# Graph attention on one core: the SP queue moves a graph's transposed pieces before it stores the former graph's output, and the pieces lie 576 floats apart instead of 544

## The chip, the cores and the metric

The kernel runs on one core of a Trainium2 chip. The metric is the device time of one execution in microseconds (us): the median of several runs. One execution was also recorded by the hardware profiler; its span, from the first to the last instruction, is what the traces below show.

## The reference, cut to what matters

32 graphs, each with 512 nodes of 512 features. For every graph:

```python
Q = x @ Wq
K = x @ Wk
V = x @ Wv
sc = einsum('bld,bmd->blm', Q, K) * scale
sc = where(adj == 0, -inf, sc)
w = softmax(sc, axis=-1)
out = einsum('blm,bmd->bld', w, V)
y = x + out @ Wo + bo
return layer_norm(y, gamma, beta)
```

All in float32.

## The kernel before, in words

The two weight products Wq·Wk and Wv·Wo are made once, ahead of the graphs (`m_qk`, `m_vo`), so a graph needs four products of 512x512x512: queries (`q_t` = x·m_qk), scores (`q_t`·x), values (`v` = x·m_vo) and attention (probabilities·`v`). Every float32 operand is held as a high and a low part (`_hi`, `_lo`), and every product is three matmuls (high·high, high·low, low·high) per block of 128: 48 matmuls of 128x512 a product, 192 a graph. ACT writes the high parts (line 298), DVE the low ones (line 390).

TensorE (PE) runs the graphs in one long stream: scores of graph b, queries of b+1, attention of b, values of b+1, and so on; lines 226 to 228 are the matmuls of scores, queries and values, lines 258 to 260 those of the attention. For the last graph, 31, the order is scores(31), values(31), attention(31).

In between stands the softmax, in four rows of blocks (i = 0 to 3, 128 nodes each). DVE adds the mask and takes the maximum (line 412), ACT takes the exponential and the row sum (line 310), and DVE transposes the 32x32 blocks inside `probs` into the tile `blocks` (line 432). What is transposed inside a block must still change partitions: 16 DMAs of 32 partitions by 513 floats (512 probabilities and the row sum) carry pieces of `blocks` into `p_t_lo` (function `move_blocks`, line 162). ACT then writes `p_t_hi` from each quarter of `p_t_lo` (`high_pt`, which waits for the four moves of that quarter), and DVE overwrites the quarter with its low part (`low_pt`). PE's attention for i = 0 to 3 waits for `p_t_lo` 1 to 4.

After the attention DVE takes the reciprocal of the row sums (line 441), scales, adds the residual (line 449) and gathers the layer norm's moments (lines 417, 420). POOL makes the deviation (lines 550 to 555), ACT normalises `y` (line 316), POOL multiplies by gamma (line 560) and adds beta (line 563); that raises `out_ready`. The last graph has its own ending, row by row (lines 528, 532, 578 to 584, and four stores at line 216).

Every DMA is issued by SP, one after another; a wait there holds everything behind it. A graph's list on that queue (function `graph` of the SP program) is: load the residual rows `x` of the next graph (line 166, waits for `resid_ready` and `y_ready`), load `x_t_raw` of the graph after it (line 153, waits for `xt_lo`), store the output of the former graph (line 172, waits for `out_ready` of that graph), move the 16 pieces (line 162, waits for `blocks_ready`, all four transposes), load the next adjacency (line 156, waits for `masked`). Graph 0 has no former graph to store, graph 30 no `x_t_raw` to load, and graph 31 only the store and the moves. `y` and `resid` have two buffers each; `p_t_lo`, `blocks`, `x_t_raw` and `adj_raw` one.

Both `p_t_lo` and `blocks` have four rows of `RUN_ROOM` floats in each partition, of which 513 are used.

Of the kernel before, what the change touches and what calls it, by code (L numbers as in the profile page):

```python
# [25 lines left out]
Q = 32  # L26
QUADS = P // Q
RUN = 512 + 1
RUN_ROOM = 512 + 32


def graph_attention(nc, xT, x, adj, wqT, wkT, wvT, wo, bo, gamma, beta, out):
# [10 lines left out]
    with ExitStack() as ctx:  # L43
        def sb(name, shape, dt=F32):
            return ctx.enter_context(nc.sbuf_tensor(name, shape, dt))
# [13 lines left out]

        p_t = sb("p_t_hi", [P, R, L], F32R), sb("p_t_lo", [P, R, RUN_ROOM], F32R)  # L60
        x_t_raw = sb("x_t_raw", [P, C, L])
# [4 lines left out]

        blocks = sb("blocks", [P, QUADS, RUN_ROOM])
        resid = [sb(f"resid{k}", [P, R, D]) for k in range(2)]
# [81 lines left out]
        @block.sync  # L150
        def _(sp):
            def load_xt(b):
                sp.dma_start(x_t_raw[:], xT[b]).then_inc(xt_loaded, 16)

            def load_adj(b):
                sp.dma_start(adj_raw[:], adj[b]).then_inc(adj_loaded, 16)

            def move_blocks(b):
                sp.wait_ge(blocks_ready, STEPS * b + STEPS)
                for a in range(QUADS):  # L160
                    for q in range(QUADS):
                        sp.dma_start(p_t[1][Q * q:Q * q + Q, a, :RUN].bitcast(F32),  # L162
                                     blocks[Q * a:Q * a + Q, q, :RUN]).then_inc(pt_moved[a], 16)

            def load_x(b, par):
                sp.dma_start(resid[par][:], x_rows[b]).then_inc(x_loaded, 16)

            def store(b, par, first=False):
                if not first:
                    sp.wait_ge(stored, 16 * b)  # L170
                sp.wait_ge(out_ready, STEPS * b + STEPS)
                sp.dma_start(out_rows[b], y[par][:]).then_inc(stored, 16)

            def graph(b, par, ahead=2, behind=True, second=False):
                if ahead >= 1:
                    sp.wait_ge(resid_ready, STEPS * b + STEPS)
                    if behind:
                        sp.wait_ge(y_ready, STEPS * b)
                    load_x(b + 1, 1 - par)
                if ahead >= 2:  # L180
                    sp.wait_ge(xt_lo, STEPS * b + 2 * STEPS)
                    load_xt(b + 2)
                if behind:
                    store(b - 1, 1 - par, first=second)
                move_blocks(b)
                if ahead >= 1:
                    sp.wait_ge(masked, STEPS * b + STEPS)
                    load_adj(b + 1)

            for k in range(2 * C):  # L190
                for w in (2 * (k // C), 2 * (k // C) + 1):
                    c = k % C
                    sp.dma_start(w_raw[w][:, c, :], w_src[w][P * c:P * c + P, :]).then_inc(w_loaded[k], 16)
            load_xt(0)
            for row, tile in ((gamma, gamma_bc), (beta, beta_bc), (bo, bo_bc)):
                sp.dma_start(tile[:], row.rearrange("(a d) -> a d", a=1).broadcast_to([P, D])).then_inc(ln_loaded, 16)
            load_adj(0)
            sp.wait_ge(xt_lo, STEPS)
            load_xt(1)
            sp.wait_ge(w_lo, 4 * C)  # L200
            load_x(0, 0)
            graph(0, 0, behind=False)
            graph(1, 1, second=True)
            with sp.Fori(2, B - 4, 2) as b:
                graph(b, 0)
                graph(b + 1, 1)
            graph(B - 4, 0)
            graph(B - 3, 1)
            graph(B - 2, 0, ahead=1)
            graph(B - 1, 1, ahead=0)  # L210
            for i in range(R):
                if i < R - 1:
                    sp.wait_ge(last_out, i + 1)
                else:
                    sp.wait_ge(last_chunk_out, 1)
                sp.dma_start(out_rows[B - 1][:, i, :], y[1][:, i, :]).then_inc(last_stored, 16)
            sp.wait_ge(stored, 16 * (B - 1))
            sp.wait_ge(last_stored, 16 * R)
# [405 lines left out]
```

## Time and profile before

| what | value |
|---|---|
| time, median of 3 runs | 1447.9 us (1447.41 to 1448.49) |
| time of the profiled execution | 1448.41 us |
| its span | 1446.6 us |
| PE busy | 1422.2 us, 98% |
| DVE, POOL, ACT busy | 772.1, 584.2, 494.6 us |
| granted TensorE clock, mean | 0.996 of full speed |
| DMA | 173.09 MB, the queue of SP busy 36.8% of 16 engines' span |

The profiled execution's time is 1.8 us over its span and 0.5 us over the median of the runs. A graph takes some 43.5 us in the middle of the program. In the rows further down an instruction has its start and its duration in us, the engine (SPq is SP issuing a DMA), the line, what it writes and reads, and in square brackets how long its engine stood idle before it and on whom it waited.

### The profile page before, as it was taken

The numbers are of one execution on the slowest core, as the hardware profiler recorded it, in microseconds if no ns is written. First come the engines' busy times: TensorE is split into PE (matmuls) and PEld (weight loads), VectorE is DVE, ScalarE is ACT, GpSimd is POOL, SyncE is SP. The second block draws the span as 40 slices with busy tenths as digits, with TensorE's granted clock in tenths as the row PEclk, the third lists the DMA queues.
The fourth block names the chain that finished last, engine by engine and source line by source line (L and its number), as shares of the span: only waits on it lengthen the run. The fifth ranks groups of instructions, "written<-read, shape, count | busy, mean of one in ns | idle before, by whom it ended". The sixth has DMA issues, their size and how long they took to land.

```text
span 1446.6 us, 17723 instructions
## 1 busy us (share of the span) xinstructions
PE 1422.2 (98%) x6240; PEld 1175.2 (81%) x6240; DVE 772.1 (53%) x1629; ACT 494.6 (34%) x920; POOL 584.2 (40%) x518
## 2 busy tenths in 40 slices
PE   8999999999999999999999999999999999999994
PEld 6888888888888888888888888888888888888883
DVE  5455554555554555554555544555545555545554
ACT  4333333333333333233333243333243333242331
POOL 1153335553335553345543345543345543345514
PEclk9999999999999999999999999999999999999998
DMA  6233424333433343433343333334343334343322
GB/s 254 75 129 117 145 88 129 116 132 116 131 101 120 122 136 116 120 112 115 124 136 119 110 123 112 124 126 131 98 134 109 123 118 143 90 142 102 102 59 88
DMA packets 70386, 173.09 MB, mean 120 GB/s; under 512 B 10592, under 2 KB 10592, under 8 KB 62176
## 3 DMA queue, kind: packets, MB, share of 16 engines
q1 hardware_dynamic: 70368, 172.86, 36.8%
q8 instruction: 10, 0.16, 0.0%
q14 instruction: 8, 0.07, 0.0%
HBM read 105.64 MB, written 33.55 MB: 96 GB/s over the span
## 4 chain that ended last, share of the span: by engine, by line
PE 94%; SPq 1%; DVE 1%; issue 1%; POOL 1%; DMA 1%; ACT 0%; POOLq 0%; DVEq 0%
PE bank L228 23%; PE bank L227 23%; PE bank L226 23%; PE bank L259 8%; PE bank L260 8%; PE bank L258 8%; SPq L162 1%; PE bank L269 1%; PE bank L270 1%; PE bank L271 1%; DMA adj_raw<-in_adj 0%; POOL y L560 0%; POOL y L563 0%; DVE y L449 0%; DVE stats L417 0%
## 5 line engine op out<-in xcount | busy, mean ns | idle before, releaser
L550 POOL TENSOR_TENSOR var_eps<-mean_var,eps 128x4 f32<-128x4 f32 x31 | 18.5, 598 | 763.8 <-DVE mean_var L420 763.8
L258 PE MATMUL bank<-v_hi,p_t_hi 128*128 128x512 f32 x512 | 200.1, 391 | 8.4 <-DVE p_t_lo L390 8.4
L260 PE MATMUL bank<-v_hi,p_t_lo 128*128 128x512 f32 x512 | 201.7, 394 | 0.0
L259 PE MATMUL bank<-v_lo,p_t_hi 128*128 128x512 f32 x512 | 201.5, 394 | 0.0
L316 ACT ACTIVATE y<-y,neg_mean_rstd,rstd 128x512 f32<-128x512 f32 x124 | 91.0, 805 | 317.3 <-POOL neg_mean_rstd L555 317.3
L226 PE MATMUL bank<-x_t_hi,m_qk_hi 128*128 128x512 f32 x512 | 199.2, 389 | 0.0
L227 PE MATMUL bank<-x_t_lo,m_qk_hi 128*128 128x512 f32 x512 | 199.2, 389 | 0.0
L228 PE MATMUL bank<-x_t_hi,m_qk_lo 128*128 128x512 f32 x512 | 199.2, 389 | 0.0
L226 PE MATMUL bank<-m_vo_hi,x_t_hi 128*128 128x512 f32 x512 | 199.2, 389 | 0.0
L227 PE MATMUL bank<-m_vo_lo,x_t_hi 128*128 128x512 f32 x512 | 199.2, 389 | 0.0
L226 PE MATMUL bank<-x_t_hi,q_t_hi 128*128 128x512 f32 x512 | 199.2, 389 | 0.0
L227 PE MATMUL bank<-x_t_lo,q_t_hi 128*128 128x512 f32 x512 | 199.2, 389 | 0.0
L228 PE MATMUL bank<-x_t_hi,q_t_lo 128*128 128x512 f32 x512 | 199.2, 389 | 0.0
L228 PE MATMUL bank<-m_vo_hi,x_t_lo 128*128 128x512 f32 x512 | 199.2, 389 | 0.0
L310 ACT ACTIVATE probs<-bank,neg_max 128x512 f32<-128x512 f32 x128 | 88.4, 690 | 285.5 <-DVE neg_max L412 285.5
L412 DVE CUSTOM_DVE_ANT_0 bank<-bank,adj_raw 128x512 f32<-128x512 f32 x128 | 89.0, 695 | 168.1 <-issue 168.1
L546 POOL TENSOR_TENSOR resid<-resid,bo_bc 128x512 f32<-128x512 f32 x128 | 162.5, 1306 | 36.0 <-DMA resid<-in_x 36.0
L560 POOL TENSOR_TENSOR y<-y,gamma_bc 128x512 f32<-128x512 f32 x124 | 156.6, 1297 | 35.7 <-ACT y L316 35.7
L390 DVE TENSOR_TENSOR q_t_lo<-bank,q_t_hi 128x512 fp32r<-128x512 f32 x128 | 88.3, 689 | 135.2 <-ACT q_t_hi L298 135.2
L390 DVE TENSOR_TENSOR v_lo<-bank,v_hi 128x512 fp32r<-128x512 f32 x128 | 82.8, 686 | 143.7 <-ACT v_hi L298 143.7
L563 POOL TENSOR_TENSOR y<-y,beta_bc 128x512 f32<-128x512 f32 x124 | 156.2, 1294 | 0.0
L390 DVE TENSOR_TENSOR p_t_lo<-p_t_lo,p_t_hi 128x512 fp32r<-128x512 f32 x128 | 88.6, 693 | 119.6 <-ACT p_t_hi L298 119.2
(67 smaller groups left out, 2125.0 us busy)
## 6 DMA issues: line engine op xcount, KB each, us to landing
p_t_lo<-blocks SPq DMA_DIRECT2D x512, 64.1 KB, 2.0
x_t_raw<-in_xT SPq DMA_DIRECT2D x32, 1024.0 KB, 4.8
adj_raw<-in_adj SPq DMA_DIRECT2D x32, 1024.0 KB, 5.0
resid<-in_x SPq DMA_DIRECT2D x32, 1024.0 KB, 5.3
out_y<-y SPq DMA_DIRECT2D x31, 1024.0 KB, 4.4
resid<-in_wqT SPq DMA_DIRECT2D x4, 256.0 KB, 3.8
resid<-in_wkT SPq DMA_DIRECT2D x4, 256.0 KB, 4.0
y<-in_wvT SPq DMA_DIRECT2D x4, 256.0 KB, 5.6
```

The costliest lines, as they stand in the source:

```text
L226: pe.matmul(bank[:], a_hi[:, c, a_cols], b_hi[:, c, :], start=(c == 0), stop=False)
L227: pe.matmul(bank[:], a_hi[:, c, a_cols], b_lo[:, c, :], start=False, stop=False)
L228: last = pe.matmul(bank[:], a_lo[:, c, a_cols], b_hi[:, c, :], start=False, stop=(c == C - 1))
L258: pe.matmul(half[i][:], p_hi[:, i, cols(j)], v_hi_part[:, j, :], start=(j == 0), stop=False)
L259: pe.matmul(half[i][:], p_hi[:, i, cols(j)], v_lo_part[:, j, :], start=False, stop=False)
L260: done = pe.matmul(half[i][:], p_lo[:, i, cols(j)], v_hi_part[:, j, :], start=False, stop=(j == R - 1))
L316: act.activation(y[par][:, i, :], y[par][:, i, :], ACT.Identity, bias=neg_mean_rstd[:, par, i:i + 1], scale=rstd[:, par, i:i + 1]).then_in ...
L390: dve.tensor_tensor(dst, src, high_part.bitcast(F32), ALU.subtract).then_inc(signal, 1)
L412: dve.tensor_tensor_reduce(half[i][:], half[i][:], mask_add[:, i, :], -SCALE, 3.0e38, ALU.add, ALU.min, neg_max[:, par, i:i + 1]).then_inc ...
L546: pool.tensor_tensor(resid[par][:, i, :], resid[par][:, i, :], bo_bc[:], ALU.add).then_inc(resid_ready, 1)
L560: pool.tensor_tensor(y[par][:, i, :], y[par][:, i, :], gamma_bc[:], ALU.mult).then_inc(scaled, 1)
L563: pool.tensor_tensor(y[par][:, i, :], y[par][:, i, :], beta_bc[:], ALU.add).then_inc(out_ready, 1)
```

## The change

The store of the former graph's output goes from ahead of the moves to the end of the graph's list on SP's queue, behind the load of the next adjacency. `RUN_ROOM` becomes 576, so the rows of `blocks` and of `p_t_lo` begin 2304 bytes apart instead of 2176; both tiles grow by 512 bytes in each partition, and the tiles that are allocated after them move up.

```diff
 RUN = 512 + 1
-RUN_ROOM = 512 + 32
+RUN_ROOM = 512 + 64
...
                 if ahead >= 2:
                     sp.wait_ge(xt_lo, STEPS * b + 2 * STEPS)
                     load_xt(b + 2)
-                if behind:
-                    store(b - 1, 1 - par, first=second)
                 move_blocks(b)
                 if ahead >= 1:
                     sp.wait_ge(masked, STEPS * b + STEPS)
                     load_adj(b + 1)
+                if behind:
+                    store(b - 1, 1 - par, first=second)
```

The other four engines have the same instructions in the same order as before. On SP, in the second of the two graphs that the loop's body holds (line 204; ISA and REGISTER_ALU rows are waits and their values), minus is before and plus is now:

```order
 L153 ISA
 L153 DMA x_t_raw<-in_xT 128x2048
+L162 DMA p_t_lo<-blocks 32x513 x16
+L156 DMA adj_raw<-in_adj 128x2048
 L170 REGISTER_ALU
 L172 ISA
 L172 DMA out_y<-y 128x4x512
-L162 DMA p_t_lo<-blocks 32x513 x16
-L156 DMA adj_raw<-in_adj 128x2048
 L204 REGISTER_ALU
```

The store, with its waits (lines 170 to 172), has gone behind the 16 moves and the adjacency.

The end of SP's program, graphs 30 and 31, before:

```order
L166 DMA resid<-in_x 128x4x512
L172 DMA out_y<-y 128x4x512
L162 DMA p_t_lo<-blocks 32x513 x16
L156 DMA adj_raw<-in_adj 128x2048
L172 DMA out_y<-y 128x4x512
L162 DMA p_t_lo<-blocks 32x513 x16
L216 DMA out_y<-y 128x512 x4
```

The same stretch now:

```order
L166 DMA resid<-in_x 128x4x512
L162 DMA p_t_lo<-blocks 32x513 x16
L156 DMA adj_raw<-in_adj 128x2048
L172 DMA out_y<-y 128x4x512
L162 DMA p_t_lo<-blocks 32x513 x16
L172 DMA out_y<-y 128x4x512
L216 DMA out_y<-y 128x512 x4
```

Store(29) now stands behind the adjacency of graph 31, and the 16 moves of graph 31 ahead of store(30).

## Rows read from the trace of the kernel before

**Rows 1.** The page, part 1: busy time and share of the span.

```profile
PE 1422.2 (98%) x6240; PEld 1175.2 (81%) x6240; DVE 772.1 (53%) x1629; ACT 494.6 (34%) x920; POOL 584.2 (40%) x518
```

**Rows 2.** Waits of PE, whole span, the longest: us in total, times, longest us.

```profile
PE bank L258 <- DVE p_t_lo L390: 8.4, 1, 8.4
```

**Rows 3.** Waits of the SP queue, whole span, same columns.

```profile
SPq L178 <- DVE y L449: 279.9, 30, 9.6
SPq L162 <- DVE blocks L432: 225.1, 31, 9.1
```

**Rows 4.** Timeline of SP, the last 90 us: start, duration, instruction.

```profile
1374.42 10.02 SPq L162 DMA_DIRECT2D p_t_lo<-blocks  x16
1384.48 0.58 SPq L156 DMA_DIRECT2D adj_raw<-in_adj  x1
1417.25 0.39 SPq L172 DMA_DIRECT2D out_y<-y  x1
1417.69 11.42 SPq L162 DMA_DIRECT2D p_t_lo<-blocks  x16
```

**Rows 5.** The chain that ended last, from 1400 us: start, us, what.

```profile
1412.22 4.97 POOL y L563 x4
...
1419.64 0.96 SPq L162
```

**Rows 6.** Timeline of DVE, the last 90 us.

```profile
1373.68 0.71 DVE L432 STREAM_TRANSPOSE blocks<-probs 128x512 f32<-128x512 f32 x1 [0.28 <-ACT probs L310]
...
1389.64 1.23 DVE L399 TENSOR_SCALAR adj_raw<-adj_raw 128x2048 f32<-128x2048 int32 x1 [2.35 <-DMA adj_raw<-in_adj]
...
1404.83 0.69 DVE L412 CUSTOM_DVE_ANT_0 bank<-bank,adj_raw 128x512 f32<-128x512 f32 x1 [1.40 <-issue]
...
1406.43 0.71 DVE L432 STREAM_TRANSPOSE blocks<-probs 128x512 f32<-128x512 f32 x1 [0.28 <-ACT probs L310]
...
1432.04 0.75 DVE L449 SCALAR_TENSOR_TENSOR y<-bank,row_inv,resid 128x512 f32<-128x512 f32 x1
...
1439.30 0.74 DVE L449 SCALAR_TENSOR_TENSOR y<-bank,row_inv,resid 128x512 f32<-128x512 f32 x1
```

**Rows 7.** Timeline of ACT, the last 90 us.

```profile
1385.93 0.63 ACT L298 ACTIVATE p_t_hi<-p_t_lo 128x512 fp32r<-128x512 f32 x1 [1.48 <-DMA p_t_lo<-blocks]
...
1412.98 0.60 ACT L298 ACTIVATE v_hi<-bank 128x512 fp32r<-128x512 f32 x1 [2.12 <-PE bank L228]
...
1430.55 0.63 ACT L298 ACTIVATE p_t_hi<-p_t_lo 128x512 fp32r<-128x512 f32 x1 [1.92 <-DMA p_t_lo<-blocks]
```

**Rows 8.** Timeline of PE around the end of values(31).

```profile
1415.04 0.39 PE L227 MATMUL bank<-m_vo_lo,x_t_hi 128*128 128x512 f32 x1
1415.27 0.39 PE L228 MATMUL bank<-m_vo_hi,x_t_lo 128*128 128x512 f32 x1
1424.10 0.79 PE L258 MATMUL bank<-v_hi,p_t_hi 128*128 128x512 f32 x1 [8.44 <-DVE p_t_lo L390]
```

**Rows 9.** Windows: engines' busy us, then PEclk, DMA share, GB/s.

```profile
720.50:730.00 9.50, 9.50 (x44) 7.87 (x43) 3.77 (x6) 3.96 (x7) 0.00 (x0) 1.00 0.40 97
1407.20:1417.20 10.00, 8.46 (x38) 6.67 (x36) 2.07 (x3) 3.69 (x6) 9.98 (x8) 1.00 0.00 0
1424.00:1427.20 3.20, 3.10 (x7) 2.48 (x8) 1.34 (x3) 0.63 (x1) 0.00 (x0) 0.50 0.43 103
```

**Rows 10.** Timeline of a graph in the middle: its first attention matmul, its last `p_t_lo`.

```profile
728.35 0.39 PE L258 MATMUL bank<-v_hi,p_t_hi 128*128 128x512 f32 x1
...
732.21 0.69 DVE L390 TENSOR_TENSOR p_t_lo<-p_t_lo,p_t_hi 128x512 fp32r<-128x512 f32 x1 [1.26 <-ACT p_t_hi L298]
```

**Rows 11.** DMA issues from 23.3 to 25 us: size, us from issue to landing.

```profile
x_t_raw<-in_xT SPq DMA_DIRECT2D x1, 1024.0 KB, 4.8
resid<-in_x SPq DMA_DIRECT2D x1, 1024.0 KB, 7.5
```

**Rows 12.** The page, part 6: the stores, median us to landing.

```profile
out_y<-y SPq DMA_DIRECT2D x31, 1024.0 KB, 4.4
```

## The prediction

> **What bounds the kernel now.** Read the busy shares first: PE is busy 98% of the span [rows 1]. So only the few microseconds in which PE idles, and what follows its last matmul, can be won; anything that newly stops PE in the 31 graphs before costs directly.
>
> Next the waits of PE: it waited for `p_t_lo` once in the whole run, 8.4 us long [rows 2]. The timeline of PE puts that wait at the end: values(31) issue their last matmul at 1415.27, attention(31) its first at 1424.10 [rows 8].
>
> Then the queue of SP. Its moves waited for `blocks_ready` 31 times out of 32 [rows 3]. There the queue had passed the store and stood waiting for the transposes, so the store delayed nothing. The one that did not wait is the last: in graph 31 the transposes end at 1406.43 + 0.71 = 1407.14 [rows 6], and the moves are issued from 1417.69 [rows 4]. Between them the queue stands at store(30), whose output POOL completes at 1412.22 + 4.97 = 1417.19 [rows 5]. The DMA engines move nothing in these ten microseconds [rows 9].
>
> What the end then hangs on is DVE: it makes four outputs, the first at 1432.04, the fourth at 1439.30, so 2.42 apart [rows 6]. The first needs the last quarter of `p_t_lo`, and that the last moves.
>
> **The order of the queue, middle graphs: 0.** Moves and adjacency no longer have the store ahead of them, but waited for the transposes anyway [rows 3], so they go when they went before. The store goes some 10 us of move issue (10.02 [rows 4]) later than its output is ready, so its own wait holds nothing. Behind it stands the next `x` load, which waits for DVE's outputs for 279.9 / 30 = 9.3 us a graph [rows 3]; issuing one store inside that time moves nothing. Its readers' rule is the `stored` wait of the graph after the next, a graph later. If the cover were gone, PE would be late by what is missing. The room: the fourth quarter's low part is done at 732.21 + 0.69 = 732.90, and PE wants it 36 matmuls of 0.23 [rows 8] after 728.35 [rows 10], at 736.6. That is 3.7 us, or 0.23 for each of 16 moves.
>
> **The adjacency ahead of a store: 0, at most 0.4.** In graph 30 the load of adjacency(31) goes out at 1384.48 [rows 4] and DVE waits 2.35 for it [rows 6]; now store(29) is right behind. The nearest row is two 1 MB loads issued within half a microsecond: the first landed in 4.8, the second in 7.5 [rows 11], so the one behind does not slow the one ahead, and I take 0.
>
> The Trainium skill, "DMA: Bandwidth & Descriptors", section "Issuing engines are not separate DMA queues", speaks against this: all transfers run on the same 16 DMA engines and interleave. By it the adjacency would land later by up to the store's own time.
>
> With the store's 4.4 [rows 12] as that upper price, DVE's chain to the transposes of graph 31 is 4.4 late. But ahead of the last mask DVE stands idle 1.40 for PE's scores [rows 6], as it does, within 0.25, ahead of the two before. These take up 4.0, and 0.4 is left: the sum would be 1436.4 instead of the 1436.0 below.
>
> **The order, last graph: -11.87.** First the start of the moves. In graph 30 the first move is issued 1374.42 - 1373.68 = 0.74 after the start of the last transpose [rows 4, 6]. For graph 31 that gives 1406.43 + 0.74 = 1407.17 instead of 1417.69: 10.52 earlier.
>
> Then their length. From the first move to the start of the fourth `p_t_hi` graph 30 takes 1385.93 - 1374.42 = 11.51, graph 31 1430.55 - 1417.69 = 12.86 [rows 4, 7], since there the first moves run into the store just issued. With the store behind them I take 11.51, so 1.35 more. The fourth `p_t_hi` starts at 1407.17 + 11.51 = 1418.68, sooner by 11.87.
>
> Is anything else late then? ACT first has to make `v_hi`(3), when PE ends values(31) at 1415.27 + 0.39 = 1415.66, and `p_t_hi` 1 to 3 in order after it: 1415.7 + 0.60 + 2 x 0.63 = 1417.6 [rows 7, 8], before 1418.68. DVE's first output comes 1432.04 - 1430.55 = 1.49 after the fourth `p_t_hi` [rows 6, 7]: 1420.17, and the fourth 7.26 later, 1427.43. PE, without its hole, starts attention(31) at 1415.50, gives the first output's bank at 1415.50 + 11 x 0.23 + 0.39 = 1418.4 and the fourth's at 1415.50 + 47 x 0.23 + 0.39 = 1426.7. Both are ahead of DVE, by 1.8 and 0.7. PE's `p_t_lo` 2 comes by about 1417.7, wanted at 1418.3; the others have more room. The clock also counts: after the hole PE ran at half (0.50 from 1424 to 1427.2 [rows 9], the 1.2 GHz level), in the stretches without one at 1.00, so attention(31) should run at 0.23 a matmul.
>
> All that follows the first output moves with it, the last four stores too. Store(30) goes out as the moves end, at about 1417.3 as before, lands in 4.4 and is waited for only at the end.
>
> **The pitch: 0.** Transfers: in a middle graph's moves the 16 DMA engines are busy 0.40 [rows 9] while moves leave every 10.02 / 16 = 0.63 [rows 4], so issuing sets the pace and a shorter piece gains nothing but on the last landing.
>
> The Trainium skill, same page, section "How a descriptor splits into AXI transactions", would have the change gain: a piece that does not begin on a multiple of 256 bytes also pays for the bytes before it. 2176 is 8.5 times 256, 2304 is 9 times, so every second piece would go from 69 beats to 65 (an estimate from that page).
>
> Six per cent of 0.40 x 0.63 = 0.25 us is 0.015, once: the sum stays the same to its first decimal. Costlier moves are bounded by the slowest regular row, 0.96 apart behind the store [rows 5]; that is a rival. DVE's transposes write with the new step: 0.71 now, other DVE operations of that size take 0.69 to 0.75 [rows 6, 10], so between -0.02 and +0.04 on the one transpose on the path. Addresses of later tiles: no row tells a price, taken as 0.
>
> **Sum.** 1448.41 (the profiled execution) - 11.87 = 1436.5; that execution stands 0.5 over the median of the runs, so 1436.0, or 0.8% faster.
>
> **The rivals.**
>
> 1. *Store(30) still meets the last moves.* It is issued within 0.2 us of the last one, whose landing is what DVE waits for. For it: it cost the first moves 1.35 before. Against it: now the moves are ahead, as in rows 11. Price 1.35 [rows 4, 7]: 1437.4.
>
> 2. *Only PE's hole is won.* If the outputs came to wait for PE, not for the pieces (attention(31) starting late on `v_lo`(3), or part of it at the half clock), the end would move with PE's start alone, by 8.44 [rows 8]: 1439.5. Against it: DVE's room of 0.7 to 1.8 above. For it: that room is small.
>
> 3. *The new pitch slows the moves, and the middle graphs pay: slower.* Place: 16 moves a graph. It decides from 0.63 + 0.23 = 0.86 between moves on. At 0.96 the fourth quarter comes 16 x 0.33 = 5.3 later, 3.7 of it covered, 1.6 a graph for 31 graphs, and 5.3 at the end: 1436.0 + 49.6 + 5.3 = 1491. Against it: DMA engines at 0.40 would have to take over twice as long for a piece.
>
> 4. *No change.* The end turns out bound by something that the queue does not set. Against it: in the chain of waits the move issue itself stands between POOL's output and ACT's `p_t_hi`. 1448.
>
> **How the numbers follow.** Forecast 0.70; rival 1 0.14, rival 2 0.09, rival 3 0.04, rival 4 0.03. Within 0.2% of 1447.9, about what a measurement can tell from no change, lies 1445.0 to 1450.8: the forecast and rivals 1 and 2 are faster (0.93), rival 4 the same (0.03), rival 3 slower (0.04). The range reaches up to rival 2 and a little over, 1439.8, and below the forecast by the spread of the runs (0.5) and as much again for prices of 0, 1434.8.
>
> **What would show it.** The first move of graph 31 at about 1407.2; the 8.4 us wait of PE gone from its waits; the first output of graph 31 near 1420.2 and its cadence still 2.42; the granted clock at 1.00 through attention(31); the waits of SP for `blocks_ready` 32 in number, those for `out_ready` nearly gone; middle graphs still some 43.5 us each with no PE wait. Wrong would be: PE waiting for `p_t_lo` in any graph before 31, moves further apart than 0.63, or a first output of graph 31 that waits for PE's matmuls.

## The result, and the profile after

| | before | changed |
|---|---|---|
| time, median | 1448.2 us (1447.41 to 1448.52, 4 runs) | 1433.51 us (1432.71 to 1434.08, 4 runs) |
| ratio, with its 95% interval | | 0.9899 (0.9882 to 0.9916) |
| profiled execution, span | 1448.41, 1446.6 | 1433.17, 1431.3 |

The change is faster by 14.7 us, 1.0%. Forecast was 1436.0 with a range from 1434.8: right in sign and in the place that it named, but 2.5 us too slow, and the time lies under the range.

The waits of PE after the change (us in total, times, longest):

```profile
PE bank L269 <- DVE x_t_lo L390: 6.2, 1, 6.2
```

The 8.4 us on `p_t_lo` [rows 2] are gone, and this list has no new wait in any graph; what is left is the first wait for the weights. The waits of SP after the change:

```profile
SPq L162 <- DVE blocks L432: 617.1, 32, 22.9
SPq L178 <- DVE y L449: 256.3, 30, 9.5
...
SPq L171 <- POOL y L563: 0.2, 1, 0.2
```

All 32 groups of moves now wait for the transposes (31 before [rows 3]), and the store hardly waits for its output any more. Then the end, first SP's timeline of the last graph:

```profile
1403.45 10.30 SPq L162 DMA_DIRECT2D p_t_lo<-blocks  x16
1414.04 0.39 SPq L172 DMA_DIRECT2D out_y<-y  x1
```

PE at the seam of values(31) and attention(31):

```profile
1411.55 0.40 PE L228 MATMUL bank<-m_vo_hi,x_t_lo 128*128 128x512 f32 x1
1411.79 0.39 PE L258 MATMUL bank<-v_hi,p_t_hi 128*128 128x512 f32 x1
```

ACT's fourth `p_t_hi`:

```profile
1415.21 0.63 ACT L298 ACTIVATE p_t_hi<-p_t_lo 128x512 fp32r<-128x512 f32 x1 [1.59 <-DMA p_t_lo<-blocks]
```

And DVE's last transpose, first output and fourth output:

```profile
1402.71 0.71 DVE L432 STREAM_TRANSPOSE blocks<-probs 128x512 f32<-128x512 f32 x1 [0.28 <-ACT probs L310]
...
1416.70 0.75 DVE L449 SCALAR_TENSOR_TENSOR y<-bank,row_inv,resid 128x512 f32<-128x512 f32 x1
...
1423.97 0.74 DVE L449 SCALAR_TENSOR_TENSOR y<-bank,row_inv,resid 128x512 f32<-128x512 f32 x1
```

The moves leave 1403.45 - 1402.71 = 0.74 after the start of the last transpose, as graph 30's did before [rows 4, 6]. PE goes from values to attention without a hole [rows 8], and the outputs come (1423.97 - 1416.70) / 3 = 2.42 apart. Counted from the last matmul of values(31), the first output came after 1432.04 - 1415.27 = 16.77 before [rows 6, 8], and after 1416.70 - 1411.55 = 5.15 now: the end is 11.62 shorter, where 11.87 were forecast.

But that seam itself comes 1415.27 - 1411.55 = 3.72 sooner, with no wait of PE between graph 0 and it in either trace. To find where, take PE's first attention matmul of graph 0 and of graph 30. Before:

```profile
73.95 0.39 PE L258 MATMUL bank<-v_hi,p_t_hi 128*128 128x512 f32 x1
...
1382.75 0.39 PE L258 MATMUL bank<-v_hi,p_t_hi 128*128 128x512 f32 x1
```

After:

```profile
73.54 0.39 PE L258 MATMUL bank<-v_hi,p_t_hi 128*128 128x512 f32 x1
...
1379.14 0.39 PE L258 MATMUL bank<-v_hi,p_t_hi 128*128 128x512 f32 x1
```

0.41 lies ahead of graph 0. Most of that is scatter of the start (in the other kernels below this point lies between 73.6 and 74.5). Thirty graphs take 1308.80 before and 1305.60 after: 43.627 and 43.520 a graph, 0.107 less each.

Where in a graph? The page, part 5 (mean ns of one in the second column behind the bar). Before:

```profile
L258 PE MATMUL bank<-v_hi,p_t_hi 128*128 128x512 f32 x512 | 200.1, 391 | 8.4 <-DVE p_t_lo L390 8.4
L260 PE MATMUL bank<-v_hi,p_t_lo 128*128 128x512 f32 x512 | 201.7, 394 | 0.0
L259 PE MATMUL bank<-v_lo,p_t_hi 128*128 128x512 f32 x512 | 201.5, 394 | 0.0
L226 PE MATMUL bank<-x_t_hi,m_qk_hi 128*128 128x512 f32 x512 | 199.2, 389 | 0.0
```

After:

```profile
L258 PE MATMUL bank<-v_hi,p_t_hi 128*128 128x512 f32 x512 | 199.3, 389 | 0.0
L259 PE MATMUL bank<-v_lo,p_t_hi 128*128 128x512 f32 x512 | 199.2, 389 | 0.0
L260 PE MATMUL bank<-v_hi,p_t_lo 128*128 128x512 f32 x512 | 199.2, 389 | 0.0
```

Before, the attention's matmuls were longer than all others of the same shape; after, all are alike. (2 ns of the 391 and some 1 ns of each 394 are the few matmuls of the last graph at half clock [rows 9].) The timeline of PE in the middle graph of rows 10, at its second row of blocks (i = 1), before the change:

```profile
731.30 0.40 PE L259 MATMUL bank<-v_lo,p_t_hi 128*128 128x512 f32 x1
731.53 0.40 PE L260 MATMUL bank<-v_hi,p_t_lo 128*128 128x512 f32 x1
731.77 0.39 PE L258 MATMUL bank<-v_hi,p_t_hi 128*128 128x512 f32 x1
731.99 0.40 PE L259 MATMUL bank<-v_lo,p_t_hi 128*128 128x512 f32 x1
732.23 0.40 PE L260 MATMUL bank<-v_hi,p_t_lo 128*128 128x512 f32 x1
```

Read the starts: 0.23 and 0.24 around every L260, the one that loads `p_t_lo` as weights, where others are 0.227 apart. Averaged over the graphs, every L260 of rows i = 1 and i = 3 costs 13 ns more, and none of rows 0 and 2: 4 x 13.3 = 53 ns a row, 107 ns a graph. Rows 1 and 3 are those that begin 128 bytes past a multiple of 256 from the start of the tile when rows are 2176 bytes apart.

The same shows once ahead of graph 0, where the two tiles of `p_t` hold the parts of a weight for the product that makes `m_vo`. From `--lines`, before and after:

```profile
L271 PE MATMUL bank<-q_t_hi,p_t_lo 128*128 128x512 f32 x16 | 6.3, 393 | 0.0
...
L271 PE MATMUL bank<-q_t_hi,p_t_lo 128*128 128x512 f32 x16 | 6.2, 389 | 0.0
```

Half of these 16 loads began 128 bytes off before, which by 13.3 ns each is 0.11 of the 0.41. They ran between 19 and 31 us, before the first move and the first store.

**Theory A**: PE reads a row more slowly when it begins off such a multiple, and the pitch of `p_t_lo` gave 3.4 us; the order gave 11.6. **Rival B**: the order gave all of it, since the store no longer runs beside the scores (the product ahead of graph 0, with no store yet, already speaks against it). **Rival C**: the pitch helped through `blocks`, whose pieces the DMAs read and DVE writes.

### The profile page after: what moved, and what is told of

It reads as the page before. It is cut to its first block, busy times and chain, and to the rows that moved or that the text cites. A ratio compares the mean times of both kernels' runs of the same rounds, so it can differ in the third digit from the quotient of the medians.

```text
span 1431.3 us, 17723 instructions
## 1 busy us (share of the span) xinstructions
PE 1416.9 (99%) x6240; PEld 1172.4 (82%) x6240; DVE 771.7 (54%) x1629; ACT 493.7 (34%) x920; POOL 584.7 (41%) x518
## 4 chain that ended last, share of the span: by engine, by line
PE 95%; DVE 1%; SPq 1%; issue 1%; DMA 1%; POOL 0%; ACT 0%; POOLq 0%; DVEq 0%; ACTq 0%
PE bank L227 23%; PE bank L226 23%; PE bank L228 23%; PE bank L259 8%; PE bank L258 8%; PE bank L260 8%; SPq L162 1%; PE bank L269 1%; PE bank L270 1%; PE bank L271 1%; DMA adj_raw<-in_adj 0%; DVE y L449 0%; DVE stats L417 0%; DVE blocks L432 0%; DMA resid<-in_wkT 0%
## 5 line engine op out<-in xcount | busy, mean ns | idle before, releaser
L259 PE MATMUL bank<-v_lo,p_t_hi 128*128 128x512 f32 x512 | 199.2, 389 | 0.0
L260 PE MATMUL bank<-v_hi,p_t_lo 128*128 128x512 f32 x512 | 199.2, 389 | 0.0
```

The source lines that it names most:

```text
L259: pe.matmul(half[i][:], p_hi[:, i, cols(j)], v_lo_part[:, j, :], start=False, stop=False)
L260: done = pe.matmul(half[i][:], p_lo[:, i, cols(j)], v_hi_part[:, j, :], start=False, stop=(j == R - 1))
```

## The experiments

**The two edits apart.** The order alone is the changed kernel with the old pitch:

```diff
-RUN_ROOM = 512 + 64
+RUN_ROOM = 512 + 32
```

> The new order of the queue with the old pitch of 544 floats. Theory A (the order gains only the end, 11.6 us by the two traces, and PE reads the rows of p_t_lo that begin off a multiple of 256 bytes more slowly, which costs 0.11 us in each graph): a graph stays at 43.63 us, L259 and L260 keep a mean above 389 ns, time 1448.2 - 11.6 = 1436.6. Rival B (the store, which no longer runs beside the scores, is what freed the attention's matmuls): a graph takes 43.52 us, L258 to L260 have 389 ns, time 1433.5.

Measured: 1436.71 us (5 runs), ratio to before 0.992 (0.9906 to 0.9933). Its PE rows on the page:

```profile
L260 PE MATMUL bank<-v_hi,p_t_lo 128*128 128x512 f32 x512 | 201.2, 393 | 0.0
L259 PE MATMUL bank<-v_lo,p_t_hi 128*128 128x512 f32 x512 | 201.0, 392 | 0.0
L258 PE MATMUL bank<-v_hi,p_t_hi 128*128 128x512 f32 x512 | 199.3, 389 | 0.0
```

A graph takes 43.63. The pitch alone is the kernel before with `RUN_ROOM = 512 + 64`:

> The new pitch of 576 floats with the old order. Theory A: a graph takes 43.52 us, L258 to L260 near 389 ns but for the last graph, PE's wait of 8 us at the end stays, time 1448.2 - 3.3 = 1444.9. Rival B: nothing moves, 43.63 us a graph, 1448.2.

Measured: 1444.98 us (10 runs), ratio 0.9976 (0.9967 to 0.9986), 43.52 a graph. PE's waits in this run:

```profile
PE bank L258 <- DVE p_t_lo L390: 8.4, 1, 8.4
PE bank L269 <- DVE x_t_lo L390: 6.3, 1, 6.3
```

So both hit theory A, and B falls. Against the runs of before beside them (median 1448.37, 14 runs) the order is worth 11.66 and the pitch 3.39. Together that is 15.05; the whole change gave 14.7 between medians that scatter by half a us each, so the edits add up. The 3.39 also agrees with the price of a graph: PE is on the path in 31 graphs (in graph 31 it is ahead of DVE), and the product ahead of graph 0 pays as much again, so 32 x 0.107 = 3.4.

**Which tile's pitch.** `p_t_lo` at 576 with `blocks` back at 544, and the reverse:

```diff
+BLOCK_ROOM = 512 + 32
...
-        blocks = sb("blocks", [P, QUADS, RUN_ROOM])
+        blocks = sb("blocks", [P, QUADS, BLOCK_ROOM])
```

> New order, p_t_lo at 576 floats, blocks back at 544. Theory A (PE as the reader of p_t_lo): as with the whole change, 43.52 us a graph, 1433.5. Rival C (the pitch helps through blocks, whose pieces the DMAs read and DVE writes): 43.63 us a graph, L259 and L260 above 389 ns, 1436.6.

```diff
+PIECE_ROOM = 512 + 32
...
-        p_t = sb("p_t_hi", [P, R, L], F32R), sb("p_t_lo", [P, R, RUN_ROOM], F32R)
+        p_t = sb("p_t_hi", [P, R, L], F32R), sb("p_t_lo", [P, R, PIECE_ROOM], F32R)
```

> New order, blocks at 576 floats, p_t_lo back at 544. Theory A: 43.63 us a graph, L259 and L260 above 389 ns, 1436.6. Rival C: 43.52 us a graph, 1433.5.

Measured: 1433.7 (4 runs) and 1436.73 (4 runs); 43.52 and 43.63 a graph. The pitch acts through `p_t_lo` alone, and that of `blocks` does nothing that can be measured (the 0.015 that the prediction priced for the pieces' transfers is too small for these runs to show). C falls.

**Where a row begins, or how far rows are apart.** Other pitches and starts of `p_t_lo` in the changed kernel, each with one line changed:

```diff
-        p_t = sb("p_t_hi", [P, R, L], F32R), sb("p_t_lo", [P, R, RUN_ROOM], F32R)
+        p_t = sb("p_t_hi", [P, R, L], F32R), sb("p_t_lo", [P, R, 512 + 16], F32R)
```

> The whole change, but p_t_lo at 528 floats (2112 bytes), so that its rows 1, 2 and 3 begin 64, 128 and 192 bytes past a multiple of 256. In the kernel before rows 1 and 3, both 128 past, cost 0.053 us each in every graph. Theory A1 (any start off a multiple of 256 costs the same): three rows, 0.16 us a graph, 43.68 us, time 1433.6 + 1.5 x 3.4 = 1438.7. Theory A2 (only a start 128 past does): one row, 43.57 us a graph, 1435.3. Theory A3 (the cost grows with the offset): rows 1 to 3 differ, 192 past costs most.

```diff
-        p_t = sb("p_t_hi", [P, R, L], F32R), sb("p_t_lo", [P, R, RUN_ROOM], F32R)
+        p_t = sb("p_t_hi", [P, R, L], F32R), sb("p_t_lo", [P, R, RUN_ROOM], F32R)[:, :, 32:]
```

> The whole change with its pitch of 576 floats, but the pieces lie 32 floats in, so all four rows of p_t_lo begin 128 bytes past a multiple of 256. Theory A (the start of a row counts): four rows, 0.213 us a graph, 43.73 us, time 1433.6 + 2 x 3.4 = 1440.4. Rival D (the distance between rows counts, not where they start): 43.52 us a graph, 1433.6.

```diff
-        p_t = sb("p_t_hi", [P, R, L], F32R), sb("p_t_lo", [P, R, RUN_ROOM], F32R)
+        p_t = sb("p_t_hi", [P, R, L], F32R), sb("p_t_lo", [P, R, 512 + 4], F32R)
```

> The whole change, but p_t_lo at 516 floats (2064 bytes), so rows 1, 2 and 3 begin 16, 32 and 48 bytes past a multiple of 256. A1: three rows, 43.68 us a graph, 1438.7. A2: nothing lost, 43.52 us a graph, 1433.6. A3: a loss smaller than with 528 floats, in between.

```diff
-        p_t = sb("p_t_hi", [P, R, L], F32R), sb("p_t_lo", [P, R, RUN_ROOM], F32R)
+        p_t = sb("p_t_hi", [P, R, L], F32R), sb("p_t_lo", [P, R, RUN_ROOM], F32R)[:, :, 4:]
```

> The whole change with its pitch of 576 floats, the pieces lying 4 floats in, so all four rows of p_t_lo begin 16 bytes past a multiple of 256. If a start 16 bytes past is free, as row 1 of the pitch of 516 floats suggests: 43.52 us a graph, 1433.6. If what made that row free was something else and any start off a multiple of 256 costs: 43.73 us a graph, 1440.3, as with 128 bytes.

Measured, with what each row of blocks takes over the 2.72 us of 12 unhindered matmuls (mean over the middle graphs):

| rows begin, bytes past a multiple of 256 | time, us | a graph, us | excess of rows 0 to 3, ns |
|---|---|---|---|
| 0, 64, 128, 192 (pitch 528) | 1438.63 | 43.69 | 0, 48, 67, 40 |
| 128 in all four | 1440.26 | 43.73 | 53, 53, 53, 53 |
| 0, 16, 32, 48 (pitch 516) | 1438.2 | 43.67 | 0, 0, 70, 56 |
| 16 in all four | 1432.95 | 43.52 | 0, 0, 0, 0 |

The run with all four rows 128 bytes off decides between the start and the distance: its rows lie 2304 apart as in the change, and every row pays. So the start counts (rival D falls), and the time follows the number of rows that begin off: two more rows of 53 ns than in the order alone, 1440.26 - 1436.71 = 3.55, for 2 x 53 ns x 32 (31 graphs and the product ahead of graph 0) = 3.4. Its matmuls:

```profile
L260 PE MATMUL bank<-v_hi,p_t_lo 128*128 128x512 f32 x512 | 203.2, 397 | 0.0
L259 PE MATMUL bank<-v_lo,p_t_hi 128*128 128x512 f32 x512 | 202.7, 396 | 0.0
L258 PE MATMUL bank<-v_hi,p_t_hi 128*128 128x512 f32 x512 | 199.3, 389 | 0.0
```

Theory A1, any start off a multiple costs the same, does not hold as it stands. Starts of 64, 128 and 192 bytes cost 0.167 us a graph for 12 loads, 13.9 ns each, near the 13.3 of 128 alone; those of 32 and 48 cost 0.147 for 8 loads, 18.3 each; those of 16 cost nothing. So the time of the pitch of 516 came within 0.5 of A1's 1438.7 by luck: two rows paid more, not three the same. The pitch of 516 left row 1 free, which none of the three forms had foreseen, and the run with 16 bytes in all four rows confirms it. With pitches of 528 and 516 part of the excess shows a few matmuls late, in the first ones of the values (11 and 20 ns more there), so the split among rows is rough; the sums of a graph are not, and the figures for a load here come from them. (Theory A2, only 128 costs, and A3, the cost grows with the offset, fall too: 64 and 192 cost as well, and 32 and 48 cost more than 128.)

**The streamed operand.** In L259 `v_lo` is not loaded but streamed. Its rows 544 floats apart:

```diff
-        v = split_pair("v")
+        v = sb("v_hi", [P, C, D], F32R), sb("v_lo", [P, C, D + 32], F32R)[:, :, :D]
```

> The whole change, but v_lo, which L259 streams through PE as the moving operand, has rows 544 floats apart, so two of its four begin 128 bytes past a multiple of 256. Theory A with PE's loaded operand only (p_t_lo is loaded as weights by L260): nothing moves, L258 to L260 at 389 ns, 43.52 us a graph, 1433.6. Rival E (the streamed operand pays too): eight of the 48 attention matmuls a graph are slower by 13 ns, 0.11 us a graph, 1437.

Measured: 1434.99 us, 43.57 a graph. Its L259 on the page:

```profile
L259 PE MATMUL bank<-v_lo,p_t_hi 128*128 128x512 f32 x512 | 200.7, 392 | 0.0
```

Neither expectation held: the streamed operand pays too, but half of what a loaded one does. Each row of blocks takes 13 ns more, which has two matmuls with an odd j of `v_lo`: 6.7 each.

**A shorter end.** The chain of the changed kernel shows two things behind PE at the end: DVE's four outputs wait for the last quarter although the first needs only the first, and DVE's last operation runs beside an addition of POOL and takes 1.74, where the same kind of operation takes 0.78 a few rows earlier:

```profile
1425.69 0.78 DVE L528 SCALAR_TENSOR_TENSOR y<-y,mean_var,gamma_bc 128x512 f32<-128x512 f32 x1
1426.90 1.74 DVE L532 SCALAR_TENSOR_TENSOR y<-y,rstd,beta_bc 128x512 f32<-128x512 f32 x1 [0.44 <-POOL rstd L580]
```

POOL's addition beside it:

```profile
1426.84 1.25 POOL L584 TENSOR_TENSOR y<-y,beta_bc 128x512 f32<-128x512 f32 x1
```

In the edit the DVE program of graph 31 makes output 0 between the low parts of quarters 2 and 3, and adds beta to row 2 instead of POOL (the store of that row then waits for DVE):

```diff
-            for i in range(1, R):
-                low_pt(B - 1, i)
-            inverse_sums(B - 1, 1)
+            low_pt(B - 1, 1)
+            low_pt(B - 1, 2)
             for i in range(R):
+                if i == 1:
+                    low_pt(B - 1, R - 1)
+                if i <= 1:
+                    rows = slice(0, 1) if i == 0 else slice(1, R)
+                    dve.reciprocal(row_inv[:, 1, rows], p_t[1][:, rows, L].bitcast(F32)).then_inc(inv_ready, 1)
+                    dve.wait_ge(inv_ready, B + i)
...
+            dve.wait_ge(last_z, R - 1)
+            dve.tensor_tensor(y[1][:, R - 2, :], y[1][:, R - 2, :], beta_bc[:], ALU.add).then_inc(last_third_out, 1)
...
-            last_shift(R - 2)
```

> The whole change, and in the last graph DVE makes the first output before the last quarter's low part, and adds beta to the third row itself, so that POOL's addition no longer runs beside DVE's last operation (1.74 us there, 0.78 for an operation of that size elsewhere). By the trace of the change the fourth output then comes about 0.8 us sooner (bounded by PE's last matmul), and the last operation ends 0.7 sooner again: 1433.6 - 1.5 = 1432.1. If the outputs were not what the end hangs on, 1433.6.

Measured: 1431.62 us (1431.02 to 1432.21, 4 runs), ratio to before 0.9886 (0.9869 to 0.9902). Its DVE at the end:

```profile
1423.39 0.74 DVE L452 SCALAR_TENSOR_TENSOR y<-bank,row_inv,resid 128x512 f32<-128x512 f32 x1
...
1425.81 0.68 DVE L541 TENSOR_TENSOR y<-y,beta_bc 128x512 f32<-128x512 f32 x1
1426.41 0.74 DVE L544 SCALAR_TENSOR_TENSOR y<-y,rstd,beta_bc 128x512 f32<-128x512 f32 x1
```

The last operation ends at 1427.15 instead of 1428.64, 1.5 sooner as expected, and takes 0.74 with no addition of POOL beside it. The split is a little off: the fourth output comes 0.6 sooner, not 0.8, and the last operation gains 0.9 more, not 0.7. The two medians, 1431.62 and 1433.51, differ by 1.9 and their runs don't overlap, though the two kernels weren't timed side by side. It is the fastest version of the study.

## Why the prediction was right or wrong

**The order, middle graphs: 0.** Right. In the order alone a graph takes 43.63 as before, and its list of PE's waits has only the one for the first weights.

**The order, last graph: -11.87.** Right in the links that set the time, 11.66 in the run that has this edit alone. The 0.2 that lack are in the issue of the moves: 10.30 for 16 instead of graph 30's 10.02, with a pause of 0.38 between the seventh and the eighth. From the first move to the fourth `p_t_hi` it took 1415.21 - 1403.45 = 11.76, not 11.51. A pause of 0.38 stands in the moves of graph 31 before the change too, after the fifth; I had taken all of that graph's 1.35 extra for the store's. The 1.49 from the fourth `p_t_hi` to the first output and the 2.42 between outputs came as worked out.

One link was wrong without harm: `p_t_lo` 2 was to be done some 0.6 before PE wants it. The first two low parts ran beside POOL's additions and took 1.06 and 1.29 instead of 0.69 (the second row of DVE merges two, of 1.29 and 0.68):

```profile
1408.46 5.49 POOL L563 TENSOR_TENSOR y<-y,beta_bc 128x512 f32<-128x512 f32 x4
...
1410.50 1.06 DVE L390 TENSOR_TENSOR p_t_lo<-p_t_lo,p_t_hi 128x512 fp32r<-128x512 f32 x1
...
1413.22 1.89 DVE L390 TENSOR_TENSOR p_t_lo<-p_t_lo,p_t_hi 128x512 fp32r<-128x512 f32 x2
```

The second was done at 1413.22 + 1.29 = 1414.51, just when PE wanted it, 12 matmuls of 0.227 after 1411.79. PE lost some 0.2 there:

```profile
1414.57 0.50 PE L258 MATMUL bank<-v_hi,p_t_hi 128*128 128x512 f32 x1
1414.91 0.40 PE L259 MATMUL bank<-v_lo,p_t_hi 128*128 128x512 f32 x1
```

The outputs did not wait for it, as PE was still ahead of DVE.

The store behind the last moves (rival 1) cost nothing: the last graph's moves land in 2.0 at most.

**The adjacency ahead of a store: 0, at most 0.4.** The time was right, the reason for it was not: the transfer was slowed, and the room worked out beside the 0 took that up. The page of the change, part 6:

```profile
adj_raw<-in_adj SPq DMA_DIRECT2D x32, 1024.0 KB, 6.7
...
out_y<-y SPq DMA_DIRECT2D x31, 1024.0 KB, 8.4
```

Both were quicker before, the store at 4.4 [rows 12], the adjacency by this line of the same part:

```profile
adj_raw<-in_adj SPq DMA_DIRECT2D x32, 1024.0 KB, 5.0
```

So a load with a store right behind it does share the engines, unlike the two loads of rows 11, and the rule of the Trainium skill, "DMA: Bandwidth & Descriptors", section "Issuing engines are not separate DMA queues", agrees in direction. DVE's wait for adjacency(31) grew from 2.35 [rows 6] to 3.98, and its idle time ahead of the masks took that up:

```profile
1387.61 1.23 DVE L399 TENSOR_SCALAR adj_raw<-adj_raw 128x2048 f32<-128x2048 int32 x1 [3.98 <-DMA adj_raw<-in_adj]
...
1401.11 0.69 DVE L412 CUSTOM_DVE_ANT_0 bank<-bank,adj_raw 128x512 f32<-128x512 f32 x1 [1.40 <-issue]
```

Ahead of the fourth mask DVE still stands idle 1.40, as before.

**The pitch: 0.** This step failed: the term is worth -3.4 (3.39 in the run that has this edit alone). The prediction asked what the pitch does to the DMAs that carry the pieces and to DVE that writes them, and for "addresses of later tiles" it took 0 since "no row tells a price". It left out the reader on the bound: PE loads `p_t_lo` as weights, 16 times a graph, and half of these began 128 bytes off, at 13.3 ns each. The sign "middle graphs still some 43.5 us each" could not show it either: a graph took 43.63 before and 43.52 after, and both pass for that. The price did stand in the page of before, as 394 ns for L259 and L260 beside 389 for other matmuls of the same shape. On an engine busy 98% of the span, 5 ns in 1024 matmuls are 5 us, of which the half clock of the last graph is one part and the pitch the rest. The lower end of the range had no term for a gain from the pitch, though its costs from above were bounded; that is why the time fell out below. (The sum for that end is also 0.2 off: 0.5 and as much again below 1436.0 is 1435.0, not 1434.8.)

**The rivals.** PE's hole alone (1439.5) fell, as DVE had the room that was worked out: it makes the first output at 1416.70, some 2.0 after PE finished that bank (1411.79 + 11 x 0.227 + 0.39 = 1414.68). No change (1448) fell with the time. Moves slowed by the new pitch (1491) did not come; they leave 0.63 apart as before (10.30 for the last 16, with the pause). The clock stayed at 1.00 through attention(31), as this window of the change shows (PEclk is third from the end):

```profile
1411.80:1423.00 11.20, 11.20 (x49) 8.73 (x47) 9.32 (x17) 3.72 (x6) 5.25 (x7) 1.00 0.38 124
```

## What to carry to other kernels

Where one engine is busy all the time, compare the mean duration of its equal-shaped groups first: a few nanoseconds between them, times thousands, is a gain that no wait shows, and the operands' addresses are among its causes. When the step between rows of a tile changes, cost it for every reader and writer, the matmul that loads it above all. An in-order queue that hides its waits in the middle of a pipeline shows them at the last iteration, where nothing follows to cover them; read that iteration by itself.

## What was not expected of the hardware

- A matmul whose loaded operand has rows that begin 128 bytes past a multiple of 256 (counted from the start of the tile) holds PE up by 13.3 ns more, about half of it ahead of that matmul and half behind. Rows at 64, 128 and 192 bytes cost 13.9 a load on average, rows at 32 and 48 cost 18.3, and 16 bytes past cost nothing. A streamed operand 128 bytes off cost 6.7 ns. What in the engine or the memory makes it so, and why 16 bytes are free, stays open; only these offsets were tried, and the tile's absolute address was not varied.
- A 1 MB store right behind a 1 MB load lands in 8.4 us instead of 4.4, and delays the load by 1.7 (6.7 instead of 5.0 to landing), though the load was issued first.
- DVE's `p_t_lo` for the first quarter of the last graph takes 1.06 instead of 0.69 beside POOL's additions, that for the second 1.29, and the last operation 1.74 beside one, against 0.74 without. The Trainium skill, "SBUF — State Buffer", section "Who interferes with whom", has a DVE instruction with two inputs in SBUF, the memory that holds the tiles, contend with a GpSimd (POOL) instruction that reads SBUF; these rows agree with that, and the run with the shorter end, which took POOL's addition away, brought the last operation back to 0.74.
